# Attention logits of one graph layer moved from VectorE to TensorE, and DRAM tables shared by four layers

## The edit

Layer 1 gets its logits otherwise. The bonds are copied to PSUM and added in pieces of 8, 8, 8 and 4 columns, each as soon as its gathers have landed; TensorE transposes pairs of columns (128x128), ScalarE moves them to SBUF, and TensorE multiplies each by a 128x4 matrix `el_w` into a bank of logits, which VectorE reads. The product and its reduction on VectorE go. The last of the 56 chunks is worked in two parts, of 16 and 12 columns, with an own layout and store for the first. In DRAM the three x tables become one, and the four arrays of sums become views of one. The setup computes `el_w` in place of the vectors broadcast to 128 partitions.

```diff
+        self.x_tables = 3 * [dram("x_table", [n, FD])]
+        sums = dram("sums", [e * max(self.width)])
+        self.sums = [sums[0:e * w].rearrange("(e w) -> e w", w=w) for w in self.width]
-        self.x_tables = [dram(f"x_table{k}", [n, FD]) for k in (1, 2, 3)]
-        self.sums = [dram(f"sums{k}", [e, w]) for k, w in enumerate(self.width)]
...
 def edge_phase_1(p):
+    wide = 2 * QUAD
+    pieces = [(first, min(first + wide, J)) for first in range(0, J, wide)]
...
-        product = ph.sb("product", [P, J, 2, FD])
+        ph.cut, ph.cut_laid, cut_summed = 2 * wide, ph.sem("cut_laid"), ph.sem("cut_summed")
...
+        @block.tensor
+            def turn(i, b, k):
+                e.wait_ge(added, at(i, per, m + 3))
+                e.wait_ge(moved, at(i, per, m + 1))
+                for j in range(first, end, 2):
+                    last = e.transpose(t_ps[k % 2][:, (j - first) // 2, :],
+                                       g[b][:, j:j + 2, :].rearrange("p j f -> p (j f)"), p.ident[:, :])
+                last.then_inc(turned, 1)
+            def multiply(i, b, k):
+                e.wait_ge(moved, at(i, per, b * each + k + 3))
+                for j in range(first, end, 2):
+                    last = e.matmul(logits[:, j:j + 2, :].rearrange("p j h -> p (j h)"),
+                                    tile_t[k % 2][:, (j - first) // 2, :], p.el_w[:, :], start=True, stop=True)
+                last.then_inc(scored, 1)
...
+        @block.scalar
+            def lay_bond(i, b, k):
+                e.wait_ge(added, at(i, per, b * each + k + 1))
+                e.activation(bond_ps[k % 2][:, 0:end - first, :], bond[b][:, first:end, :], ACT.Copy)\
+                    .then_inc(bonded, 1)
+                if k == each - 1:
+                    e.drain().then_inc(ph.attr_free[b], 1)
+            def move(i, b, k):
+                e.wait_ge(turned, at(i, per, b * each + k + 1))
+                e.wait_ge(scored, at(i, per, b * each + k + 1))
+                e.activation(tile_t[k % 2][:, 0:n, :], t_ps[k % 2][:, 0:n, :], ACT.Copy).then_inc(moved, 1)
+            def chunk(i, b, following):
+                for k in range(each):
+                    move_and_lay(i, b, k)
+                for k in (0, 1):
+                    lay_bond(*following, k)
+                ph.exponentials(e, i, b, decay)
...
         @block.vector
-                    ph.wait_gathered(e, i, b)
-                    e.wait_ge(bonded, at(i, 2, 1 + b))
-                    e.tensor_tensor(g[b][:, :, :], g[b][:, :, :], bond_ps[:, :, :], ALU.add)
-                    e.drain().then_inc(bond_used, 1)
-                    e.tensor_tensor(product[:, :, :, :], bcast(g[b][:, :, :], 2, 2),
-                                    bcast(attn_l, 1, J), ALU.mult)
-                    e.drain()
-                    e.tensor_reduce(dots, product.rearrange("p j h d -> p h j d"), AX.X, ALU.add)
+            def add(i, b, k):
+                for c in range(first // QUAD, end // QUAD):
+                    ph.wait_part(e, i, b, c)
+                e.wait_ge(bonded, at(i, per, b * each + k + 1))
+                rows_now = g[b][:, first:end, :]
+                e.tensor_tensor(rows_now, rows_now, bond_ps[k % 2][:, 0:end - first, :], ALU.add)
+                e.drain().then_inc(added, 1)
...
+            with e.Fori(0, ph.rounds - 1) as i:
                 for b in (0, 1):
+                    chunk(i, b)
+            chunk(ph.rounds - 1, 0)
+            part_of_last(0).then_inc(cut_summed, 1)
+            part_of_last(1)
```

More of the change, by code:

```diff
@@ L84, in dram @@
             return nc.dram_tensor(name, shape, dt).ap()
+        self.shape = [(4, 16), (2, 64), (1, 64), (0, 128)]
+        self.width = [h * (d + 2) if h else d for h, d in self.shape]
         n, e = self.n_rows, self.n_edges
+        self.x_tables = 3 * [dram("x_table", [n, FD])]
         self.qv_table = dram("qv_table", [n, 2 * FD])
         self.k_table = dram("k_table", [n, FD])
-        self.k_edges = dram("k_edges", [e, FD])
-        self.er_table = dram("er_table", [n, 2])
-        self.er_edges = dram("er_edges", [e, 2])
-        self.end_table = dram("end_table", [n, 1])
-        self.x_tables = [dram(f"x_table{k}", [n, FD]) for k in (1, 2, 3)]
-        self.shape = [(4, 16), (2, 64), (1, 64), (0, 128)]
-        self.width = [h * (d + 2) if h else d for h, d in self.shape]
-        self.sums = [dram(f"sums{k}", [e, w]) for k, w in enumerate(self.width)]
+        self.er_table = dram("er_table", [n, 2])
+        self.end_table = dram("end_table", [n, 1])
+        sums = dram("sums", [e * max(self.width)])
+        self.sums = [sums[0:e * w].rearrange("(e w) -> e w", w=w) for w in self.width]
+        self.er_edges = dram("er_edges", [e, 2])
+        self.k_edges = dram("k_edges", [e, FD])
         def keep(name, shape, dt=F32):
@@ L141, in __init__ @@
         self.w1_heads = keep("w1_heads", [2 * FD, FD])
-        self.attn_l = keep("attn_l", [P, 2, FD])
+        self.el_w = keep("el_w", [P, 4])
         self.attn_r = keep("attn_r", [FD, 2])
@@ L314, in search_phase @@
         dst_f = sb("dst_f", [P, p.edges_pp + 1])
-        att_wide = sb("att_wide", [FD, 2, P])
-        w1_t = sb("w1_t", [FD, 2, FD])
+        w1_t = sb("w1_t", [FD, 2, P])
         tail_wide = sb("tail_wide", [P, P])
@@ L527, in _ @@
             e.wait_ge(p.loaded, p.loads)
-            e.tensor_copy(att_wide[:, :, :], bcast(p.att_cols[:, 0:2], 2, P)).then_inc(to_pe, 1)
+            e.sem_inc(to_pe, 1)
+            e.memset(p.el_w[:, :], 0.0)
             e.tensor_tensor(p.same[:, :], dst_f[:, 1:], dst_f[:, 0:p.edges_pp], ALU.is_equal)
@@ L539, in _ @@
             e.tensor_scalar(p.chain[:, :], ps_a[:, 0, :], p.first[:, 0:1], None, ALU.is_equal)
-            e.tensor_copy(w1_t[:, :, :], ps_a[0:FD, 1:3, 0:FD])
+            for n in range(2):
+                e.tensor_copy(w1_t[:, :, n * FD:(n + 1) * FD], ps_a[0:FD, 1:3, 0:FD])
             e.drain()
@@ L546, in _ @@
             e.tensor_copy(p.chain_t[:, :], ps_a[:, 3, :])
-            e.tensor_copy(p.attn_l[:, :, :], ps_b[:, 0:2, 0:FD])
+            for n in range(2):
+                e.tensor_copy(p.el_w[n * FD:(n + 1) * FD, 2 * n:2 * n + 2], ps_b[n * FD:(n + 1) * FD, 2, 2:4])
             e.tensor_copy(p.attn_r[:, :], ps_b[0:FD, 2, 0:2])
@@ L615, in _ @@
             for k in range(2):
-                e.matmul(ps_b[:, k, 0:FD], att_wide[:, k, :], w1_t[:, k, :], start=True, stop=True)
+                e.matmul(ps_b[:, 2, 2 + k:3 + k], w1_t[:, k, :], p.att_cols[:, k:k + 1], start=True, stop=True)
             for k in range(2):
-                ins_ = e.matmul(ps_b[0:FD, 2, k:k + 1], w1_t[:, k, :], p.att_cols[:, 2 + k:3 + k],
+                ins_ = e.matmul(ps_b[:, 2, k:k + 1], w1_t[:, k, :], p.att_cols[:, 2 + k:3 + k],
                                 start=True, stop=True)
@@ L1165, in edge_phase_1 @@
     rows = 17
+    wide = 2 * QUAD
+    pieces = [(first, min(first + wide, J)) for first in range(0, J, wide)]
+    per, each = 2 * len(pieces), len(pieces)
     with ExitStack() as ctx:
@@ L1169, in edge_phase_1 @@
         bond = [ph.sb(f"bond{b}", [P, J, FD]) for b in (0, 1)]
-        product = ph.sb("product", [P, J, 2, FD])
-        bond_banks = ph.ps("bond_ps", [P, 4, 512])
-        bond_ps = bond_banks.rearrange("p n f -> p (n f)")[:, 0:J * FD].rearrange("p (j f) -> p j f", f=FD)
+        tile_t = [ph.sb(f"tile_t{u}", [P, QUAD, P]) for u in (0, 1)]
+        bond_banks = [ph.ps(f"bond_ps{u}", [P, 512]) for u in (0, 1)]
+        bond_ps = [bank.rearrange("p (j f) -> p j f", f=FD) for bank in bond_banks]
+        t_banks = [ph.ps(f"t_ps{u}", [P, 512]) for u in (0, 1)]
+        t_ps = [bank.rearrange("p (k n) -> p k n", n=P) for bank in t_banks]
+        logits = ph.ps("logits", [P, 512])[:, 0:2 * J].rearrange("p (j h) -> p j h", h=2)
         decay = ph.ps("decay", [P, 2, 512])[:, :, 0:rows * (J + 1)].rearrange("p h (f j) -> p h f j", f=rows)
-        attn_l = ph.in_bank(2 * FD).rearrange("p (h d) -> p h d", h=2)
-        dots = ph.in_bank(J * 2).rearrange("p (h j) -> p h j", h=2)
-        damped = dots
+        damped = ph.in_bank(J * 2).rearrange("p (h j) -> p h j", h=2)
         joint = ph.sb("joint", [P, 2, J])
-        bonded, bond_used = ph.sem("bonded"), ph.sem("bond_used")
+        bonded, added, turned = ph.sem("bonded"), ph.sem("added"), ph.sem("turned")
+        moved, scored = ph.sem("moved"), ph.sem("scored")
         er = ph.sb("er", [P, p.edges_pp, 2])
@@ L1181, in edge_phase_1, with cut_decay @@
         ph.split = FD + 1 + 17
-        chained = Chained(ph, bond_banks[:, 0, :], bond_banks[:, 1, :], bond_banks[:, 2, :])
+        ph.cut, ph.cut_laid, cut_summed = 2 * wide, ph.sem("cut_laid"), ph.sem("cut_summed")
+        def cut_decay(more):
+            n = 1 + (J - ph.cut if more else ph.cut)
+            flat = decay.rearrange("p h f j -> p h (f j)")[:, :, 0:rows * n]
+            return flat.rearrange("p h (f j) -> p h f j", j=n)
```

(128 more changed lines are left out.)

## The program it belongs to

```python
h_edge = ((atom[src] + bond) @ W).reshape(-1, 2, 64)      # per edge, 2 heads
el = jnp.einsum('ehd,hd->eh', h_edge, attn_l)
er = jnp.einsum('nhd,hd->nh', (atom @ W).reshape(-1, 2, 64), attn_r)
s = el + er[dst]
s = jnp.where(s > 0, s, 0.2 * s)
smax = jax.ops.segment_max(s, dst, num_segments=N)
ex = jnp.exp(s - smax[dst])
alpha = ex / jax.ops.segment_sum(ex, dst, num_segments=N)[dst]
ft = jax.ops.segment_sum(h_edge * alpha[..., None], dst, num_segments=N)
h = ft.mean(axis=1)            # then batch norm, relu
```

## Baseline

| | before |
|---|---|
| time, median of 3 runs | 12234.38 us (12233.01 to 12237.52) |
| the profiled execution's own time | 12230.29 us |
| its span | 12228.6 us |
| GpSimd busy, whole span | 6785.4 us, 55% |
| VectorE busy | 4721.0 us, 39% |
| ScalarE busy | 3335.5 us, 27% |
| TensorE busy (matmul) | 2772.7 us, 23% |
| layer 1's edge phase, first gather to the node phase's first gather | 2845.50 to 5066.24 us |

### Its profile

The page is one execution under the profiler, slowest core; times in us unless marked ns, Lnnn a source line. Parts: engine busy times, 40 slices in busy tenths (PEclk is TensorE's granted clock), DMA queues, the critical chain, the costliest instruction groups (busy, mean ns, idle before and its releaser), DMA issues. The chain is left out here.

```text
span 12228.6 us, 65857 instructions
## 1 busy us (share of the span) xinstructions
PE 2772.7 (23%) x15715; PEld 2520.0 (21%) x15715; DVE 4721.0 (39%) x6666; ACT 3335.5 (27%) x4637; POOL 6785.4 (55%) x6997
## 2 busy tenths in 40 slices
PE   2000000011000000044444444444333333332333
PEld 1000000010000000033334333334232322332323
DVE  3455555556666666432222222222331111111113
ACT  0222222233222222122222222222232332232231
POOL 6666666657777777644444444444435444544543
PEclk6555555555555555577667667666655555555556
DMA  6233333312333323222222222222111221221221
GB/s 270 91 99 96 98 98 95 99 45 75 98 97 95 97 91 97 69 75 76 76 76 76 76 76 76 76 75 76 39 42 55 62 62 55 63 62 56 62 62 52
DMA packets 366487, 982.76 MB, mean 80 GB/s; under 512 B 163828, under 2 KB 173582, under 8 KB 351652
## 3 DMA queue, kind: packets, MB, share of 16 engines
q1 hardware_dynamic: 135572, 667.06, 14.6%
q0 software_dynamic: 224608, 290.88, 10.6%
q10 hardware_dynamic: 6192, 23.73, 0.5%
HBM read 582.50 MB, written 398.69 MB: 80 GB/s over the span
## 5 line engine op out<-in xcount | busy, mean ns | idle before, releaser
L771 POOL DMA_INDIRECT se<-x_table,edge_ix x1512 | 1426.4, 943 | 1868.9 <-PEq L1343 1398.8
L771 POOL DMA_INDIRECT comb<-x_table,edge_ix x1512 | 1427.8, 944 | 1471.5 <-DMA edge_ix<-in_src 1013.4
L771 POOL DMA_INDIRECT g<-x_table,edge_ix x1512 | 1589.3, 1051 | 508.3 <-issue 508.3
L771 POOL DMA_INDIRECT qv<-qv_table,edge_ix x1484 | 1406.2, 948 | 681.6 <-issue 446.5
L889 DVE TENSOR_TENSOR_SCAN edge_val<-edge_bank,edge_val 128x464 f32<-128x464 f32 (+1 forms) x715 | 687.6, 1032 | 2472.2 <-ACT edge_val L1597 2465.8
L1565 PE MATMUL h_ps<-w_hidden,edge_comb_t 97*128 97x128 f32 x3136 | 702.1, 395 | 1923.8 <-ACT edge_comb_t L1592 991.8
L899 ACT ACTIVATE edge_sums<-edge_val 128x1904 f32<-128x1904 f32 (+3 forms) x219 | 1107.0, 5055 | 0.0
L1454 DVE TENSOR_TENSOR edge_product<-mk_ps,edge_q_now 128x256 f32<-128x256 f32 x392 | 166.4, 425 | 2363.5 <-ACT edge_msg L1393 2339.9
L1565 PEld LDWEIGHTS h_ps<-w_hidden,edge_comb_t 97*128 97x128 f32 x3136 | 615.3, 292 | 1999.8 <-ACT edge_comb_t L1592 1041.4
L1353 PE MATMUL mk_ps<-w_mk,edge_se_t 128*128 128x128 f32 x3136 | 545.4, 328 | 1659.4 <-issue 1414.3
L1353 PEld LDWEIGHTS mk_ps<-w_mk,edge_se_t 128*128 128x128 f32 x3136 | 482.7, 235 | 1709.8 <-issue 1426.8
(11 more groups left out here) (417 smaller groups left out, 9133.3 us busy)
## 6 DMA issues: line engine op xcount, KB each, us to landing
sums<-edge_sums SPq DMA_DIRECT2D x56, 1848.0 KB
sums<-edge_sums SPq DMA_DIRECT2D x55, 1792.0 KB
sums<-edge_sums SPq DMA_DIRECT2D x56, 1008.0 KB
sums<-edge_sums SPq DMA_DIRECT2D x55, 924.0 KB
edge_k<-k_edges SPq DMA_DIRECT2D x56, 896.0 KB
edge_bond<-in_edge_attr SPq DMA_DIRECT2D x56, 896.0 KB
edge_eh<-in_edge_attr SPq DMA_DIRECT2D x56, 896.0 KB
edge_qr<-in_edge_attr_n SPq DMA_DIRECT2D x56, 896.0 KB
```

The costliest lines, as they stand in the source:

```text
L771: e.indirect_dma_start(self.gather_into(u, j), None, self.gather_from, bass.IndirectOffsetOnAxis(ap=now[:, j:j + 1], axis=0))\
```

## A guess before measuring

GpSimd's gathers were taken to bound layer 1's edge phase, so savings showed only after the last gather: 5 us for the logits, 3.6 multiplies, 4.8 scans, 3 layout and store, summed to 16 us; forecast 12218 us, range 12175 to 12245.

## Timing with the edit

The edit cost 6.6% of the run time.

The change made the kernel slower: 13038.13 us (median of 8 runs, 13036.01 to 13041.75) against 12231.13 us before (8 runs, 12224.37 to 12237.52), a ratio of 1.066 [1.0649, 1.0672]. The profiled span grew from 12228.6 to 13042.5 us, by 813.9 us.

| | before | after |
|---|---|---|
| first to last gather of layer 1's edge phase | 2845.50 to 5017.59 us: 2172.1 | 2846.27 to 5792.87 us: 2946.6 |
| from there to the node phase's first gather | 48.6 | 80.3 (to 5873.18 us) |
| one chunk, mean pace of 28 gathers before, median distance of two multiplies after | 38.8 | 53.4 |

What follows compares the result with a forecast made beforehand.

Steps and rivals of the forecast that it cites:

- The gathers bound the phase at 38.8 us a chunk, and VectorE's time is hidden behind them.: Layer 1's edge phase: GpSimd's gathers set the time, 1.39 us each; time taken from VectorE in the loop buys nothing.
- The product and reduction of 3.9 us each, replaced by TensorE and ScalarE, are "hidden behind the gathers" in 55 chunks.: Layer 1's edge loop: moving 3.89 and 3.90 us a chunk off VectorE shows only after the last gather.
- A turn through TensorE and ScalarE costs 3 us at the end.: After the last gather: 7.8 us of product and reduction become a 3 us turn, 5 us saved.
- Sixteen of 28 rows of the last chunk are worked under the last twelve gathers; in all 16 us saved at the end.: Last chunk: 16.7 us of gathers hide 3.6 us of multiplies, 4.8 of scans; with the other end savings, 16 us.
- the estimated 3 us for a smaller layout and store: End of layer 1's edge phase: laying out and storing twelve rows instead of 28 saves 3 us.
- The gather might become 20 ns faster or slower, and at worst 40 ns slower.: Gathers beside the piecewise adds and copies: 20 ns moves 1568 gathers by 31 us either way; 40 ns loses 63 us.
- The shared arrays in DRAM cost nothing.: Shared tables in DRAM: they move no byte and wait for nothing new, so were given no time.
- The slower side.: Layer 1's gathers: new accesses add 40 ns each, 63 us lost, 16 won, 12281 us; slower had chance 0.10.
- the rivals: The slower way named: accesses beside the gathers add 40 ns to each, 12281 us; slower had chance 0.10.

## Looking back

### Why the time rose, and why the prediction missed it

**The main cause.** With the logits on TensorE, each chunk needs four turns TensorE, ScalarE, TensorE in a row while GpSimd gathers the next chunk. Under the later part of a burst of indirect gathers, work that TensorE's record gives as over does not reach its readers: transposes recorded as over at 4020.29 us reached ScalarE at 4035.73 us, 4.2 us after the last gather's instruction had ended. Of the signals on record, those of work that ended in the first 19 us of a burst of 35 us came at most 7.4 us late, many at once; those of work that ended later than 22 us into it came 11 to 16 us late, all of them. In 53 of 56 chunks the third of the four pieces waited over 8 us in this way. The logits of chunk n are therefore finished only when the rows of chunk n+1 have landed. With two row buffers, GpSimd may not gather chunk n+2 until VectorE has multiplied chunk n, so it stands still: 979.8 us of a wait that did not exist. The gathers' burst (34.7 us), their landing (4.2) and the rest of the chunk's work (14.5) come one after the other, 53.4 us a chunk where the gathers' own pace was 38.8.

What shows it: with the logits alone put back on VectorE the kernel took 12278.72 us beside 12268.94 us before, so the loss is in that part. With plain transfers of as many bytes in place of the gathers, issued by SyncE or by GpSimd, also while TensorE worked, the changed kernel took 12110 to 12151 us, 114 to 123 us below the kernel before as timed beside it, and none of layer 1's 448 completions came late. With indirect gathers of the very rows that the plain transfers read it took 13059.64 us. And with a wait that kept a chunk's gathers back until the logits of the chunk before were done it took 12632.38 us, less than without the wait, though still 363 us above the kernel before. The plain transfers don't fetch the edges' sources, so those are measurements, not versions.

The Trainium skill, page "Perfetto Trace Analysis", section "Tensor Engine Instruction (MATMUL, LD_WEIGHTS)", says that the profiler works out a matmul's end from its size, and that the semaphore is raised only when PSUM acknowledges the writes. The trace agrees that the two can lie apart: the recorded end is 4020.29 us, the signal comes at 4035.70 and the reader moves at 4035.73 us, and nothing in TensorE's own rows shows the gap.

**Step by step.**

- *The gathers bound the phase at 38.8 us a chunk, and VectorE's time is hidden behind them.* Right of the kernel before. The change itself broke it.
- *The product and reduction of 3.9 us each, replaced by TensorE and ScalarE, are "hidden behind the gathers" in 55 chunks.* This step failed. It did not ask whether the new chain moves while gathers are in flight. Alone it fits: with plain transfers a chunk took about 37 us. Beside indirect gathers the chain stood still in nearly every chunk, for 8 to 16 us, which put the two in a row: 774.5 us more from the first to the last gather. The kernel before shows the same hold already, in layer 2, where TensorE works beside indirect gathers: the page's row of those gathers has GpSimd idle for 1398.8 us until TensorE releases a row buffer, and in the timeline ScalarE gets the result of matmuls recorded as over at 5686.44 us only at 5711.98, after the burst of gathers:

```profile
5686.05 0.39 PE L1356 MATMUL qo_ps<-w_qe,edge_q_t 128*128 128x128 f32 x2
...
5706.41 0.94 POOL L771 DMA_INDIRECT se<-x_table,edge_ix  x1 [0.30 <-issue]
5711.98 0.38 ACT L1391 ACTIVATE edge_q_now<-qo_ps 128x256 f32<-128x256 f32 x1 [19.94 <-DMA picked<-in_dst_table,found_row_u]
```

Of the 392 such signals of layer 2 in the kernel before, 56 came over 8 us late, the latest 27.0 us, and they did so again in the run with halved plain transfers in layer 1, whose layer 2 kept its indirect gathers. Not all of the 1398.8 us need be this hold, but the hold itself could have been read before the change was made.
- *A turn through TensorE and ScalarE costs 3 us at the end.* Too small even without the hold. A turn of one piece of 8 columns took 3.5 us where nothing held it; the two turns of the last twelve columns, with no gather left, took 5.7 us in the changed kernel (5843.56 to 5849.28), and a whole chunk's four took 11.7 us from ScalarE's first move to VectorE's reading with plain transfers, against 7.8 us for the product and reduction.
- *Sixteen of 28 rows of the last chunk are worked under the last twelve gathers; in all 16 us saved at the end.* They were not. With the logits on VectorE the end took 50.7 us against 48.6: VectorE came to the first part only 9.1 us ahead of the last gather's end, not 16.7, and was still at it when the second part's rows had landed. In the changed kernel the end took 80.3 us, because the chunk before the last got its logits at 5801.73 us, after all gathers were over at 5792.87, and nothing was left to hide under. Of this saving only the estimated 3 us for a smaller layout and store came: from the last scan's end to the node phase's first gather it took 16.8 us before and 13.5 after.
- *The gather might become 20 ns faster or slower, and at worst 40 ns slower.* The sign was open, the size wrong: it fell from 1051 to 943 ns, a gain of 163 us of busy time, which the new wait ate. With the logits back on VectorE it was 1058 ns. That does not show the product and reduction to be the cause: before the change, gathers that lay mostly beside these two took 1009 and 1007 ns in the mean, those beside the multiply by the weights 1240, and those with VectorE idle 1075. After it no gather ran beside a multiply any more, as GpSimd waits for its end.
- *The shared arrays in DRAM cost nothing.* Right: with them and the logits on VectorE the ratio was 1.0008 [0.9999, 1.0018], and layer 2's gathers took 1426.5 us, as before (1426.4).
- *The slower side.* It was priced at 12281 us, as dearer gathers. The way it came, a stall of the new engine that closes a ring through the two row buffers, was not among the rivals.

### What to carry to other kernels

When work moves to an idle engine, count the handshakes in series that it adds to a chunk, and ask whether each can end while the bound stage runs; a chain that is long but hidden becomes the bound through the buffers' release as soon as something holds it. TensorE beside GpSimd's indirect gathers meets such a hold here: short turns between TensorE and another engine belong outside the later part of a burst, or a third row buffer has to cover them (not tried). Keeping the gathers back altogether was no way to a gain: 12632.38 us. Before moving work, look how the engine fares beside the same traffic elsewhere in the profile at hand; here layer 2 showed it. When a consumer waits long after a matmul's recorded end, take the end as an estimate and look for what else ends just before the consumer moves, rather than trust the releaser that the profile names.

### What the hardware showed that was not expected

- Beside indirect gathers 157 of the 411 completions of TensorE that the trace records in layer 1 came over 1 us late, up to 16.1 us; beside plain transfers, from either queue, all 448 came 0.01 us after the recorded end. The recorded completions of ScalarE's copies and VectorE's adds in the same phase all came within 0.02 us. The Trainium skill, page "SBUF — State Buffer", section "SBUF: two separate sides", says that TensorE's port never waits on anyone and that transfers and compute don't slow each other. The measured 15.4 us between a transpose's recorded end and its reader, late beside indirect gathers alone, differs in effect, and the measurement decides; that it is a wait at SBUF is not shown. Where it is held, in the array, in the write to PSUM or in the signal, no run here tells apart; nor what of the indirect form does it, the making of its descriptors or its transfers; nor why the hold sets in only some 20 us into a burst in layer 1 and 11 to 14 us into one in layer 2.
- A gather took 943 ns with the logits on TensorE, in bursts with a pause after each, and 1051 to 1058 ns with them on VectorE, without pauses. What slows it there is open.
- SyncE's issue of a store in layer 1 took 1.40 us at the median in the kernel before and with the logits back on VectorE, and 0.36 us with plain transfers from GpSimd in place of the gathers. In the changed kernel it took 0.36 us beside indirect gathers as well, so the indirect form alone does not explain it.
